# Adding the attention mask on Vector, with each head's minimum, instead of on Tensor

## The edit

The mask is now +1e30 where a key is hidden, and q is scaled by the negated factor, so that the banks hold negated scores. For each head Vector runs one `tensor_tensor_reduce`: it adds the mask to the head's 128 or 192 columns in place in PSUM and takes their minimum into `nb`. Scalar's exponential has scale -1. The mask products on Tensor are gone, and each row's semaphore is raised by its last score product.

```diff
--- before.py
+++ after.py
@@ constants
-NEG = -1e30
+FAR = 1e30
@@ Pool, the mask's constant (both affine_select lines alike)
-            pool.affine_select(out=mask1[:], in_=mask1[:], compare_op=ALU.is_ge, fill=NEG, base=64,
+            pool.affine_select(out=mask1[:], in_=mask1[:], compare_op=ALU.is_ge, fill=FAR, base=64,
...
@@ -758,7 +758,7 @@
                 elif kind == "q":
                     qm.wait(act, j, 1)
                     sc.wait(act, j - 1, 3 * ROWS)
-                    act.activation(q_hi[:].rearrange("p g t -> p (g t)"), bank(j, "B", kind)[:], ACT.Copy, scale=SCALE
+                    act.activation(q_hi[:].rearrange("p g t -> p (g t)"), bank(j, "B", kind)[:], ACT.Copy, scale=-SCALE
                                    ).then_inc(qh.sem, 1)
                 elif kind == "k":
 
@@ -781,7 +781,7 @@
                         h = 2 * r + m
                         dst = P0[:, g, h] if b == 0 else P1[:, g, h, T - WIN:T]
                         last = act.activation(dst, bank(j, "B", kind, b, part=r)[:, n * wid:(n + 1) * wid], ACT.Exp,
-                                              bias=nb[:, j, q, g, r, m:m + 1], accum_out=den[:, j, g, q, h:h + 1])
+                                              bias=nb[:, j, q, g, r, m:m + 1], scale=-1.0, accum_out=den[:, j, g, q, h:h + 1])
                     last.then_inc(ex.sem, 1)
                 elif kind == "ptrans" and at[1] != 1:
                     u, b = at
@@ -925,7 +925,7 @@
                     last.then_inc(kc.sem, 1)
                 elif kind == "q":
                     qh.wait(dve, j, 1)
-                    dve.scalar_tensor_tensor(q_lo[:].rearrange("p g t -> p (g t)"), bank(j, "B", kind)[:], SCALE,
+                    dve.scalar_tensor_tensor(q_lo[:].rearrange("p g t -> p (g t)"), bank(j, "B", kind)[:], -SCALE,
                                              q_hi[:].rearrange("p g t -> p (g t)").bitcast(F32), ALU.mult,
                                              ALU.subtract).then_inc(qc.sem, 1)
                 elif kind == "v":
@@ -940,14 +940,15 @@
 
                     b, r = at
                     sc.wait(dve, j, ROWS * b + r + 1)
-                    scores = bank(j, "B", kind, b, part=r)
-                    if b == 0:
-                        dve.tensor_reduce(nb[:, j, 0, :, r], scores[:].rearrange("p (g m w) -> p g m w", g=DH, m=2),
-                                          AX.X, ALU.max, negate=True).then_inc(nbs.sem, 1)
-                    else:
-                        dve.tensor_reduce(nb[:, j, 1, b - 1, r],
-                                          scores[:, :2 * WIN].rearrange("p (m w) -> p m w", m=2),
-                                          AX.X, ALU.max, negate=True).then_inc(nbs.sem, 1)
+                    pb = bank(j, "B", kind, b, part=r)
+                    q, heads, mask = (0, [(g, m) for g in range(DH) for m in range(2)], mask0) if b == 0 else \
+                        (1, [(b - 1, m) for m in range(2)], mask1[:])
+                    wid = P if b == 0 else WIN
+                    for n, (g, m) in enumerate(heads):
+                        keys = pb[:, n * wid:(n + 1) * wid]
+                        last = dve.tensor_tensor_reduce(keys, keys, mask, 1.0, FAR, ALU.add, ALU.min,
+                                                        nb[:, j, q, g, r, m:m + 1])
+                    last.then_inc(nbs.sem, 1)
                 elif kind == "ptrans" and at[1] == 1:
                     u = at[0]
                     tt.wait(dve, j, 3 * u + 2)
@@ -1136,20 +1137,19 @@
                         kc.wait(pe, j, 1)
                         qc.wait(pe, j, 1)
                     banks = [take(j, "B", kind, b, part=r) for r in range(ROWS)]
-                    groups, queries, keys, mask = ((0, 1), slice(0, P), slice(0, P), mask0) if b == 0 else \
-                        ((b - 1,), slice(P, T), slice(T - WIN, T), mask1)
+                    groups, queries, keys = ((0, 1), slice(0, P), slice(0, P)) if b == 0 else \
+                        ((b - 1,), slice(P, T), slice(T - WIN, T))
                     wid = keys.stop - keys.start
                     views = [pb[:, :2 * len(groups) * wid].rearrange("p (g m w) -> p g m w", m=2, w=wid) for pb in banks]
                     for n, g in enumerate(groups):
                         for q_, k_ in ((q_lo, Kx_hi), (q_hi, Kx_lo), (q_hi, Kx_hi)):
+                            done = n == len(groups) - 1 and k_ is Kx_hi and q_ is q_hi
                             for r in range(ROWS):
                                 rows = slice(32 * r, 32 * r + 32)
-                                nc.tensor.matmul(views[r][:, n], q_[rows, g, queries], k_[rows, g, :, keys],
-                                                 start=n == 0 and q_ is q_lo, stop=False)
-                    for r in range(ROWS):
-                        nc.tensor.matmul(views[r].rearrange("p g m w -> p (g m) w"), ident_b[:],
-                                         mask[:].unsqueeze(1).broadcast_to([P, 2 * len(groups), wid]), start=False,
-                                         stop=True).then_inc(sc.sem, 1)
+                                last = nc.tensor.matmul(views[r][:, n], q_[rows, g, queries], k_[rows, g, :, keys],
+                                                        start=n == 0 and q_ is q_lo, stop=done)
+                                if done:
+                                    last.then_inc(sc.sem, 1)
                 elif kind == "ptrans":
                     u, b = at
                     g, first = u // 2, HU * (u % 2)
```

More of the change, by code:

```diff
@@ L643, in _ @@
                                    pattern=[[-1, P]], channel_multiplier=1).then_inc(s_const, 1)
-            pool.affine_select(out=mask1[:], in_=mask1[:], compare_op=ALU.is_ge, fill=NEG, base=64,
+            pool.affine_select(out=mask1[:], in_=mask1[:], compare_op=ALU.is_ge, fill=FAR, base=64,
                                pattern=[[-1, WIN]], channel_multiplier=1).then_inc(s_const, 1)
             pool.wait_ge(s_const, CONST_ONES + 3)
-            pool.affine_select(out=mask1[:], in_=mask1[:], compare_op=ALU.is_ge, fill=NEG, base=0,
+            pool.affine_select(out=mask1[:], in_=mask1[:], compare_op=ALU.is_ge, fill=FAR, base=0,
                                pattern=[[1, WIN]], channel_multiplier=-1).then_inc(s_const, 1)
```

## What the kernel has to compute

```python
x = _layernorm(x + selective_scan_block(x))          # stages P and S
x = _layernorm(x + ternary_gated_ffn(x))             # stage A
x = _layernorm(x + sliding_window_attention(x))      # stage B
x = _layernorm(x + gated_ffn(x))                     # stage C
...
# in stage B, for each head: query a sees keys b with 0 <= a - b <= 64
scores = jnp.einsum('bhncd,bhnkd->bhnck', qc, kc) * SCALE
scores = jnp.where(mask[None, None], scores, -jnp.inf)
attn = jax.nn.softmax(scores, axis=-1)
out = jnp.einsum('bhnck,bhnkd->bhncd', attn, vc)
```

## Baseline

| what | value |
| --- | --- |
| time, median of 3 runs | 177.65 us (175.63 to 179.08) |
| the profiled execution's own time | 177.95 us |
| its span, slowest core | 176.2 us (cores 172.7 to 176.2) |
| PE busy | 145.3 us, 82% |
| DVE busy | 138.3 us, 79% |
| ACT busy | 120.5 us, 68% |
| POOL busy | 91.9 us, 52% |
| chain that ended last, largest lines | PE L1008 16%, PE L1163 5%, PE L1110 5%, ACT L783 3% |

### Profiler output for the unedited kernel

One profiled execution on the slowest core, in us unless ns is written; L12 is line 12 of the kernel. 1 busy time (PEld: TensorE's weight loads), 2 busy tenths in 40 slices (PEclk: granted clock), 3 DMA queues, 4 the chain that ended last, 5 costly groups with the idle time before them and its releaser, 6 DMA issues. The chain is left out here.

```text
span 176.2 us, 3388 instructions; the slowest of 8 cores (172.7 to 176.2 us)
## 1 busy us (share of the span) xinstructions
PE 145.3 (82%) x1170; PEld 126.5 (72%) x1170; DVE 138.3 (79%) x273; ACT 120.5 (68%) x315; POOL 91.9 (52%) x64
## 2 busy tenths in 40 slices
PE   7863794582798473996999999999999999999990
PEld 2541683471787463996998879867789899999980
DVE  0179999999999989886888888788975568538963
ACT  2288999988869991487566997969997324354200
POOL 7103989999999996257297770008200242050121
PEclk9999569669659998799999999999999999999998
DMA  5499999999638590000000000000000000000011
GB/s 121 97 282 200 320 244 168 331 150 301 150 110 267 178 259 16 0 0 4 0 2 6 0 0 0 4 4 0 0 6 0 0 4 2 0 0 4 0 59 60
DMA packets 8672, 14.74 MB, mean 84 GB/s; under 512 B 784, under 2 KB 4560, under 8 KB 8656
## 3 DMA queue, kind: packets, MB, share of 16 engines
q1 hardware_dynamic: 8656, 14.54, 31.3%
HBM read 13.94 MB, written 0.59 MB: 83 GB/s over the span
## 5 line engine op out<-in xcount | busy, mean ns | idle before, releaser
L844 DVE TENSOR_TENSOR_SCAN hs<-ps,hs 128x512 f32<-128x512 f32 x24 | 28.0, 1205 | 0.8 <-ACT ps L714 0.8
L714 ACT ACTIVATE ps<-delta,A_neg 128x255 f32<-128x255 f32 x64 | 27.0, 462 | 2.4 <-DVE hs L844 1.7
L783 ACT ACTIVATE P<-ps,nb 128x128 f32<-128x128 f32 (+1 forms) x64 | 24.4, 435 | 2.8 <-DVE nb L945 2.7
L488 POOL TENSOR_TENSOR hs<-hs,cs 128x1024 f32<-128x1024 f32 x8 | 18.9, 2362 | 0.8 <-POOL th L488 0.3
L895 DVE SCALAR_TENSOR_TENSOR th<-th,ps 128x256 f32<-128x256 f32 x32 | 13.0, 416 | 7.8 <-ACT gate L743 6.2
L1038 PE MATMUL ps<-ident,hs 128*128 128x128 f32 x96 | 16.8, 332 | 2.2 <-POOL hs L488 2.1
L660 POOL TENSOR_TENSOR rstd<-var_eps,half_neg 128x2 f32<-128x2 f32 (+1 forms) x10 | 6.4, 645 | 20.1 <-DVE var_eps L867 20.0
L1038 PEld LDWEIGHTS ps<-ident,hs 128*128 128x128 f32 x96 | 14.1, 174 | 3.8 <-POOL hs L488 3.6
L479 POOL TENSOR_TENSOR hs<-du,bs 128x1024 f32<-128x1024 f32 x4 | 10.3, 2584 | 11.5 <-DVE hs L479 11.5
L783 ACT ACTIVATION_READ_ACCUMULATOR P<-ps,nb 128x1 f32 x64 | 15.9, 248 | 0.0
L1062 PE MATMUL ps<-ident,b_tok 128*128 128x128 f32 x40 | 7.6, 323 | 9.0 <-DVE hs L479 5.4
(11 more groups left out here) (175 smaller groups left out, 521.3 us busy)
## 6 DMA issues: line engine op xcount, KB each, us to landing
cs<-bc_rows SPq DMA_DIRECT2D x8, 256.0 KB, 7.9
gate<-bc_rows SPq DMA_DIRECT2D x8, 256.0 KB, 6.9
bs<-bc_rows SPq DMA_DIRECT2D x6, 256.0 KB, 8.8
w_raw<-wupT SPq DMA_DIRECT2D x1, 1024.0 KB, 6.0
w_raw<-wgateT SPq DMA_DIRECT2D x1, 1024.0 KB, 11.1
w_raw<-wdownT SPq DMA_DIRECT2D x1, 1024.0 KB, 13.7
w_gate<-wgT SPq DMA_DIRECT2D x1, 1024.0 KB, 10.2
w_up<-wuT SPq DMA_DIRECT2D x1, 1024.0 KB, 6.7
```

Of the source, the lines that this page charges most:

```text
L488: eng.tensor_tensor(hs_slots[g % STATES], hs_slots[g % STATES], cs[g % SLOTS_C][:].unsqueeze(2).broadcast_to([P, 2, DH, T]), ALU.mult).the ...
L714: last = act.activation(dA[g % len(dA)][:, h, 1:], delta[j][:, h, 1:], ACT.Exp, scale=A_neg[:, h, i:i + 1])
L783: last = act.activation(dst, bank(j, "B", kind, b, part=r)[:, n * wid:(n + 1) * wid], ACT.Exp, bias=nb[:, j, q, g, r, m:m + 1], accum_out= ...
L844: dve.tensor_tensor_scan(flat, dA[(j * NS + i) % len(dA)].rearrange("p h t -> p (h t)"), flat, 0.0, ALU.mult, ALU.add).then_inc(scn.sem, 1)
```

## Forecast, written ahead of the run

No engine was taken as the only limit, but a chain of waits across Pool, Vector, Tensor and Scalar. Terms +1.3 +0.4 +0.8 -1.1 = +1.4 us, rounded up to about +2.5, gave 180.2 us, range 176.3 to 184.5.

## Timing with the edit

Run time went up by 2.8%.

| | before | changed |
| --- | --- | --- |
| median | 178.37 us (175.63 to 188.94, 4 runs) | 181.78 us (180.98 to 181.84, 4 runs) |
| ratio to before | 1 | 1.028, 95% interval 1.017 to 1.039 |
| profiled execution, its time | 177.95 us | 181.84 us |
| its span, slowest core | 176.2 us | 180.1 us (cores 175.0 to 180.1) |
| PE / DVE / ACT busy, slowest core | 145.3 / 138.3 / 120.5 us | 146.1 / 143.1 / 121.6 us |

A forecast was written before the change was run, and what follows sets the result against it.

The forecast's parts named there:

- Four and two operations replace one: On Vector, two-tensor operations replace each row's reduction: +0.4 us for each of 8 rows, +0.1 for each of 16, about 5 us.
- At most 1.1 us of the products' 4.5 us comes back: On Tensor, 24 mask products of 0.19 us go; only 0.34 and 0.76 us of them stand on the chain after 97 us.
- The chain of waits: Path through Pool, Vector and Tensor's turn to the second sequence's scores, nb, about 7 us of Scalar's exponentials, then Tensor.
- Vector makes the deviation and turn 1 of the second sequence late by 1.3 us: About 2 us more Vector work before var_eps, against 0.9 us idle between 94 and 104 us; Tensor waits for turn 1.
- The second sequence's first exponential waits 0.4 us longer: At the second sequence's start, Scalar's first exponential waits for a longer first row on Vector, +0.4 us.
- Vector then feeds Scalar late by 0.8 us: In the second sequence Vector, 7.19 of 8 us busy from 117 to 125, feeds Scalar late by an estimated 0.8 us.
- the sum of the terms: Around the chain shown: +1.3 +0.4 +0.8 -1.1 = +1.4 us.
- Rounding it up to +2.5: Added to the sum around the chain, since an operation with accumulated output may cost more than a plain one: 180.2 us.

## Looking back

### Why the prediction was right in direction and range, and where a step of it failed

The kernel became slower, 181.78 us with a ratio of 1.028 (1.017 to 1.039), where 180.2 us with a range of 176.3 to 184.5 had been forecast. The forecast's 2.5 us are a ratio of 1.014, so the measured loss is about twice the one forecast. A time within 2% had been called the likeliest (0.48), and the interval neither bears that out nor excludes it.

The main cause: a mask added head by head on Vector costs Vector about 5.7 us more, and Tensor has to wait for what Vector does behind it. With the added operations alone (the mask products kept) the stretch from the first sequence's first row minimum to the turn of the first sequence before stage C took 39.0 us on the one core that kept its full clock, against 36.3 before, so +2.7 us; the missing products gave back 0.6 us of it; and the lower clock behind Tensor's longest wait cost 1.1 us on the slowest cores. That is 2.7 - 0.6 + 1.1 = 3.2 us, and the stretch of the slowest core was indeed 39.5 us. Behind it nothing changed (45.6 to 45.9 us to the end in every kernel). The slowest core's span grew by 3.9 us; the other 0.7 us are a later start of the stretch, which differs from core to core in either kernel.

- "Four and two operations replace one; starts 0.25 to 0.30 us apart at 128 columns and 0.30 to 0.35 at 192, about 5 us in all": right. Measured 0.25 and 0.31 us, about 5.7 us, with a separate read of the accumulator after each operation that mostly overlaps the next. The sum was a little low because it set the new starts against the old reductions' durations of 0.68 and 0.55 us, while these started 0.61 and 0.47 us apart.
- "At most 1.1 us of the products' 4.5 us comes back": right, and close. With mask and products left out the stretch took 35.8 us against 36.3, and where Vector carried its added work the missing products shortened it by 0.6 us. The first minimum itself came 0.3 us sooner after the work ahead of it, since the four mask products that had preceded it were gone. That makes 0.7 to 1.0 us in all. The chain of waits was the right place to read this from: Tensor's busy share of 82% was not.
- "Vector makes the deviation and turn 1 of the second sequence late by 1.3 us": right, 1.0 us at full clock (14.0 against 13.0 us), with the products kept as well. The deviation (the layer norm's, by which Vector scales the input of the turn) was not alone in it: Tensor's transposes ahead of the turn had waited 0.59 us for Scalar, and ended when that input was ready, at 107.5 us. Two of eight cores had another 1.2 us there, from a fallen clock that was not foreseen.
- "The second sequence's first exponential waits 0.4 us longer": right. From the start of the first minimum to the first exponential it took 118.97 - 117.83 = 1.14 us, against 117.02 - 116.29 = 0.73.
- "Vector then feeds Scalar late by 0.8 us": this step failed. Scalar came to the next block's exponentials 0.3 us late at full clock and 0.6 on the slowest core, with 0.32 us of waiting for Vector, and the loss did not pass through there: with one read of Vector's moved ahead, Scalar was on time again and the stretch was still 1.7 us longer than before. The wait fell on Tensor: 2.21 us instead of 0.21 for `o_ch`, the read by Vector that frees a bank, which stands behind the four first score rows in Vector's list. With those four rows treated as before, the wait shrank to 0.2 us, and with it 2.1 us of the loss went (37.4 against 39.5 us). From the second sequence's first minimum on, that kernel took as long to stage C as the one before, 14.1 us, against 15.4 in the changed one at full clock; the added work of the eight rows behind showed no cost. The forecast had followed only the hand-over from minimum to exponential, and not the banks that Vector's other pieces free.
- Nothing in the forecast spoke of Tensor's clock. Behind the idle 2.2 us seven of eight cores ran at a granted clock of 0.63 to 0.72 on average, and eight products took up to 3.6 us instead of 1.9. When Tensor made its products for v a second time in that wait, it did 1.4 us more work, idled 0.78 us and kept its clock there on all eight cores, and on the four cores that had not lost the clock earlier the stretch was 38.4 us, where the changed kernel's slowest core took 39.5.

So the sum of the terms came to +1.4 us, against 3.2 us on the slowest core. Rounding it up to +2.5 had been meant for a costlier operation on Vector; what filled that margin was Tensor's wait for a bank and the clock. That the forecast came as near as it did is in this part luck.

Moving the freeing read ahead of one row and a 1.2 us cast gave back 0.4 us of the stretch at full clock (38.0 against 38.4), and the time was 181.4 us: Tensor then waited 0.97 us for a bank of Scalar's and 1.11 us for the next copy on Vector. It is mostly the total of Vector's work ahead of these two reads that counts there, and less their order.

What stays open: why the clock fell early, in the first sequence, on 2 of the changed kernel's 8 cores, while others kept it after nearly the same idling (on core 5, where it fell, 0.33, 0.17 and 0.81 us within 2.6 us). It was seen only in kernels that had both the added Vector work and the missing products in the first sequence, such as on 4 of 8 cores with v made twice and on 2 of 8 with the second sequence's first block put back; with the products kept it showed on none of 8, and with Vector's added work left out on none of 8. One execution each can't settle it. Which cores start late in the first place (90.5 to 94.8 us for the first minimum after, 90.7 to 94.1 before) lies ahead of the change, and adds noise of more than a per cent to the slowest core's time.

### What to carry to other kernels

When work moves from Tensor to an engine that runs a mixed in-order list, ask which banks its later pieces free, and count the wait on Tensor: a reading piece behind four lengthened rows cost more here than the rows' own results did. Work taken off Tensor where it waits anyway is worth little (0.4 to 0.7 us of 4.5 when taken away alone), and a wait that grew from 0.2 to 2.2 us brought the clock down on most cores, and so was paid for twice. One operation for a row of four heads was cheaper here than four with an accumulator each, 0.61 us against 1.00, though each of the four also adds the mask.

### What the hardware showed

- Where Tensor had idled for 1.7 to 2.2 us, it lost its full clock on 7 of 8 cores in two kernels (changed, and with the mask products kept) and on 4 of 8 in a third (only the second sequence's first block on Vector); where it had idled for 0.69 or 0.78 us at that place, on none of 8. The same program at the same wait kept it on other cores. With the clock fallen, products of 256 columns started 0.21 us apart instead of 0.12.
- Extra products without use made the stretch shorter: with 1.4 us of them inside the wait it took 38.4 us on four cores instead of up to 39.5, the same as on the one core of the changed kernel that had kept its clock. The whole times, 180.55 us against 181.78, point the same way, but the intervals of their ratios overlap.
- A Vector operation with an accumulator output appears as two instructions, the second of 143 ns; the pair started every 0.25 us at 128 columns and every 0.31 us at 192.
- The times of one point of the program agree between cores to about 0.2 us when clocks agree (36.23 to 36.40 us over eight cores before, 38.38 to 38.40 on four cores with v made twice), so this stretch of one execution separates kernels that whole runs leave within their intervals.
